# A selective scan in which GpSimd makes the drive of every fourth state from rows of B spread by a transfer

## The diff under test

`scan_inputs` evicts all 96 rows of its PSUM tile to float `cd` (before: 56), ahead of the bf16 eviction instead of behind it, and stores the float rows of B to a new DRAM tensor. In `selective_scan` the states 3, 7, 11 and 15 (`r == 3` of each turn) no longer have a `spread` on TensorE nor a `drives` on VectorE. The row of B for them comes by two transfers, 64 partitions each, into one new buffer `bb`, asked for once GpSimd has done with the buffer's last use. GpSimd multiplies it by `du`, right behind its product of the turn's first state, and the scan of the fourth state waits for that.

```diff
-        cd = ph.sb("cd", [D0 + ND, 2, L])
+        cd = ph.sb("cd", [96, 2, L])
...
                     if t == 0:
                         sp.wait_ge(s_cd, NP * (k + 1))
                         sp.dma_start(c_out[HB * k:HB * (k + 1), :], cd[0:HB, k % 2, :]).then_inc(s_c_out, 16)
+                        sp.dma_start(b32_out[HB * k:HB * (k + 1), :], cd[64:64 + HB, k % 2, :]).then_inc(s_c_out, 16)
...
                     for c, (at, w) in enumerate(parts):
                         m = NP * k + c
                         act.wait_ge(s_xdbl, m + 1)
+                        act.activation(cd[:, k % 2, at:at + w], bank(c)[:, 0:w], ACT.Copy).then_inc(s_cd, 1)
                         act.activation(bp[0][64:64 + HB, at:at + w], bank(c)[64:64 + HB, 0:w], ACT.Copy).then_inc(s_part0, 1)
-                        act.activation(cd[0:D0 + ND, k % 2, at:at + w], bank(c)[0:D0 + ND, 0:w], ACT.Copy).then_inc(s_cd, 1)
                         act.wait_ge(s_rest, m + 1)
                         act.activation(bp[1][64:64 + HB, at:at + w], rest[64:64 + HB, c % 2, 0:w],
                                        ACT.Copy).then_inc(s_part1, 1)
...
+def selective_scan(nc, u, dt_in, du_in, b_in, b32_in, c_in, params, sel, ident, y):
...
+    OWN = RING - 1
...
+        bb = ph.sb("bb", [128, HL])
...
+
+                def b_row(q):
+
+                    g, i = q // LOOPS, q % LOOPS
+                    k, t, h = thirds[g]
+                    if q:
+                        sp.wait_ge(s_bb_drive, q)
+                    for half in range(2):
+                        b = half if t == 2 else t
+                        src = b32_in[HB * k + NS * b + RING * i + OWN, HL * h:HL * (h + 1)]
+                        sp.dma_start(bb[64 * half:64 * half + 64, :], src.partition_broadcast(64)).then_inc(s_bb, 16)
 
...
@@ -755,6 +769,10 @@
                     j = KINDS * k + t
                     for s in range(NS):
                         c_row(g, s)
+                        if g == 0 and s == 0:
+                            b_row(0)
+                        if s % RING == 1 and NS * g + s >= RING:
+                            b_row((NS * g + s) // RING)
                         if g == 0 and s == RING - 1:
...
@@ -791,6 +810,10 @@
 
                             pool.wait_ge(s_gathered, n + 1)
                             pool.tensor_tensor(read[:, r, :], state[:, r, :], cb[:, r, :], ALU.mult).then_inc(s_product, 1)
+                            if r == 0:
+                                pool.wait_ge(s_bb, 32 * LOOPS * g + 32 * i + 32)
+                                pool.tensor_tensor(drive[:, OWN, :], bb[:, :],
+                                                   du[:, (KINDS * k + t) % 2, HL * h:HL * (h + 1)], ALU.mult).then_inc(s_bb_drive, 1)
 
...
-                    n = NS * g + RING * i + r
+                    n = OWN * LOOPS * g + OWN * i + r
 
                     pe.wait_ge(s_drive, n + 1)
                     for at, w in pieces:
@@ -835,16 +858,16 @@
                     pe.wait_ge(s_tile[j % 2][h], 48 * (j // 2 + 1))
                     if h == 0 and t == 0:
...
-                    for r in range(RING - 1):
+                    for r in range(OWN):
                         spread(g, 0, r)
                         if g:
                             for q in behind[r]:
                                 gather(g - 1, LOOPS - 1, q, stop=q == RING - 1)
-                    spread(g, 0, RING - 1)
                     skipped(g)
                     with pe.Fori(1, LOOPS) as i:
                         for r in range(RING):
-                            spread(g, i, r)
+                            if r < OWN:
+                                spread(g, i, r)
                             gather(g, i - 1, r)
                 for r in range(RING):
                     gather(len(thirds) - 1, LOOPS - 1, r, stop=r == RING - 1)
@@ -898,7 +921,7 @@
                 def drives(g, i, r):
 
...
-                    dve.wait_ge(s_b_spread, NS * g + RING * i + (r + 1))
...
                     dve.tensor_tensor(drive[:, r, :], b_ps, du[:, (KINDS * k + t) % 2, HL * h:HL * (h + 1)],
@@ -909,7 +932,10 @@
                     k, t, h = thirds[g]
                     n = NS * g + RING * i + r
                     dve.wait_ge(s_decay, n + 1)
-                    dve.wait_ge(s_drive, n + 2)
+                    if r < OWN:
+                        dve.wait_ge(s_drive, OWN * LOOPS * g + OWN * i + (r + 2))
+                    else:
+                        dve.wait_ge(s_bb_drive, LOOPS * g + i + 1)
 
                     dve.wait_ge(s_product, n + 1)
...
@@ -927,13 +953,15 @@
                     if g:
                         scan(g - 1, LOOPS - 1, RING - 1)
                     for r in range(1, RING):
-                        drives(g, 0, r)
+                        if r < OWN:
+                            drives(g, 0, r)
                         scan(g, 0, r - 1)
                     with dve.Fori(1, LOOPS) as i:
                         drives(g, i, 0)
                         scan(g, i - 1, RING - 1)
                         for r in range(1, RING):
-                            drives(g, i, r)
+                            if r < OWN:
+                                drives(g, i, r)
                             scan(g, i, r - 1)
                 scan(len(thirds) - 1, LOOPS - 1, RING - 1)
```

More of the change, by code:

```diff
@@ L472, in _, with scan_inputs @@
                         finish(n, [c])
-def scan_inputs(nc, u, w_x, w_dt, params, dt_out, du_out, b_out, c_out):
+def scan_inputs(nc, u, w_x, w_dt, params, dt_out, du_out, b_out, b32_out, c_out):
     HB = B * NS
@@ L537, in _ @@
                         sp.dma_start(ut[:, k % 2, :, :], u_v[k + 2]).then_inc(s_u[k % 2], 16)
-                sp.wait_ge(s_c_out, 16 * K)
+                sp.wait_ge(s_c_out, 32 * K)
                 sp.wait_ge(s_b_out, 48 * K)
@@ L590, in rows @@
                     if k >= 2:
-                        act.wait_ge(s_c_out, 16 * (k - 1))
+                        act.wait_ge(s_c_out, 32 * (k - 1))
                     if k:
@@ L677, in _ @@
                     soft(k, t)
-def selective_scan(nc, u, dt_in, du_in, b_in, c_in, params, sel, ident, y):
+def selective_scan(nc, u, dt_in, du_in, b_in, b32_in, c_in, params, sel, ident, y):
     HB = B * NS
@@ L700, in selective_scan @@
         drive, state, cb, read = (ph.sb(n, [128, RING, HL]) for n in ("drive", "state", "cb", "read"))
+        bb = ph.sb("bb", [128, HL])
         yt = ph.sb("yt", [128, 2, HL])
         ps = ph.psum("ps", [128, 8, 512])
-        (s_const, s_rate, s_skip, s_b_spread, s_drive, s_decay, s_state, s_carry, s_product, s_gathered, s_skipped,
+        (s_const, s_rate, s_skip, s_b_spread, s_drive, s_bb, s_bb_drive, s_decay, s_state, s_carry, s_product, s_gathered, s_skipped,
          s_y_taken) = (ph.sem(n) for n in (
-             "const rate skip b_spread drive decay state carry product gathered skipped y_taken").split())
+             "const rate skip b_spread drive bb bbdrive decay state carry product gathered skipped y_taken").split())
         s_pb, s_out = ([ph.sem(f"{n}{r}") for r in range(2)] for n in ("pb", "out"))
@@ L767, in _ @@
                                 sp.wait_ge(s_decay, TH * NS * j)
-                                sp.wait_ge(s_drive, TH * NS * j + 1)
+                                sp.wait_ge(s_drive, TH * OWN * LOOPS * j + 1)
+                                sp.wait_ge(s_bb_drive, TH * LOOPS * j)
                                 sp.wait_ge(s_skipped, TH * j)
@@ L772, in _ @@
                         if k:
-                            sp.wait_ge(s_b_spread, TH * NS * KINDS * k)
+                            sp.wait_ge(s_b_spread, TH * OWN * LOOPS * KINDS * k)
                         rows(k + 1)
@@ L900, in drives @@
                     k, t, h = thirds[g]
-                    dve.wait_ge(s_b_spread, NS * g + RING * i + (r + 1))
+                    dve.wait_ge(s_b_spread, OWN * LOOPS * g + OWN * i + (r + 1))
                     dve.wait_ge(s_state, NS * g + RING * i + (r + 1))
@@ L2849, in network @@
     dt, du = dram("dt", [K * KINDS, 128, L]), dram("du", [K * KINDS, 128, L])
-    b_rows, c_rows = dram("b_rows", [K, 3 * B * NS, L], BF16), dram("c_rows", [K * B * NS, L])
+    b_rows = dram("b_rows", [K, 3 * B * NS, L], BF16)
+    b32_rows, c_rows = dram("b32_rows", [K * B * NS, L]), dram("c_rows", [K * B * NS, L])
     conv_inputs(nc, xn, a["w_in"], a["params0"], a["ident"], u)
-    scan_inputs(nc, u, a["w_x"], a["w_dt"], a["params0"], dt, du, b_rows, c_rows)
-    selective_scan(nc, u, dt, du, b_rows, c_rows, a["params0"], a["one_hot"], a["ident"], y)
+    scan_inputs(nc, u, a["w_x"], a["w_dt"], a["params0"], dt, du, b_rows, b32_rows, c_rows)
+    selective_scan(nc, u, dt, du, b_rows, b32_rows, c_rows, a["params0"], a["one_hot"], a["ident"], y)
     norm_project(nc, y, a["norm_w"], a["norm_b"], a["w_out"], x0, x1)
```

## What the kernel has to compute

```python
x_dbl = einsum('bkdl,kcd->bkcl', xs, x_proj_weight)
dts, Bs, Cs = split(x_dbl, [R, R + N], axis=2)
dts = softplus(einsum('bkrl,kdr->bkdl', dts, dt_projs_weight) + dt_projs_bias)
A = -exp(A_logs)
def step(h, inp):
    u_t, dt_t, B_t, C_t = inp
    h = h * exp(dt_t[..., None] * A) + (dt_t * u_t)[..., None] * B_t[:, :, None, :]
    y_t = einsum('bkdn,bkn->bkd', h, C_t)
    return (h, y_t)
_, ys = lax.scan(step, h0, (u, dts, Bs, Cs))      # along L
ys = ys + Ds * u
```

## The kernel as it stood

| | us |
|---|---|
| median of three runs | 9226.28 |
| lowest, highest | 9221.01, 9229.33 |
| profiled execution, its time | 9226.6 |
| profiled execution, its span | 9224.8 |
| the scan stage, first GpSimd product to the end of the last (from 788.8) | about 1469 |
| GpSimd products in it (L793), busy | 1042.1, 146.5 idle just before them |
| GpSimd carry copies (L789), busy | 70.4, 510.2 idle just before them |
| VectorE drives (L904), busy | 552.1 |

### Its profile

The page is one execution under the profiler, slowest core; times in us unless marked ns, Lnnn a source line. Parts: engine busy times, 40 slices in busy tenths (PEclk is TensorE's granted clock), DMA queues, the critical chain, the costliest instruction groups (busy, mean ns, idle before and its releaser), DMA issues. The chain is left out here.

```text
span 9224.8 us, 122867 instructions
## 1 busy us (share of the span) xinstructions
PE 7596.3 (82%) x39156; PEld 3426.5 (37%) x39156; DVE 6840.0 (74%) x13876; ACT 4377.4 (47%) x8904; POOL 1593.4 (17%) x1376
## 2 busy tenths in 40 slices
PE   4955777776886899999999999953686999999994
PEld 2522333332544233333333333321365444444432
DVE  3868999998345688888888888839743666666662
ACT  0264333332323788888888888811032223232330
POOL 0004777775222000000000000004133000000000
PEclk9967999999986799999999999976885999999996
DMA  4146666666145011111011111041244434343415
GB/s 167 47 164 187 194 194 195 194 192 195 53 168 176 1 31 31 32 31 30 18 31 31 32 31 32 4 189 46 109 166 117 81 74 91 72 92 70 94 38 188
DMA packets 407149, 897.15 MB, mean 97 GB/s; under 512 B 139159, under 2 KB 243087, under 8 KB 379986
## 3 DMA queue, kind: packets, MB, share of 16 engines
q1 hardware_dynamic: 401394, 882.99, 33.5%
q10 hardware_dynamic: 5184, 7.08, 0.2%
HBM read 651.30 MB, written 238.57 MB: 96 GB/s over the span
## 5 line engine op out<-in xcount | busy, mean ns | idle before, releaser
L2381 DVE TENSOR_REDUCE at_nmax<-at_ps 128x1 f32<-128x464 f32 (+1 forms) x2160 | 1370.8, 635 | 320.1 <-PE at_ps L2205 309.8
L2310 ACT ACTIVATE at_junk<-at_ps,at_nmax 128x464 bf16<-128x464 f32 (+1 forms) x2160 | 1393.5, 645 | 367.8 <-DVE at_nmax L2381 338.8
L2355 DVE SCALAR_TENSOR_TENSOR at_w<-at_ps,at_e 128x464 f32<-128x464 f32 (+1 forms) x2160 | 1352.3, 628 | 22.3 <-PE at_ps L2205 21.6
L2306 ACT ACTIVATE at_e<-at_ps 128x464 f32<-128x464 f32 (+1 forms) x2160 | 1180.2, 547 | 118.9 <-PE at_ps L2205 115.8
L2739 ACT ACTIVATE at_w<-at_ps 128x768 f32<-128x768 f32 x648 | 524.9, 810 | 1344.0 <-PE at_ps L2668 1343.9
L793 POOL TENSOR_TENSOR ss_read<-ss_state,ss_cb 128x768 f32<-128x768 f32 x576 | 1042.1, 1809 | 146.5 <-DVE ss_state L920 109.9
L2776 DVE TENSOR_REDUCE at_nmax<-at_ps 128x1 f32<-128x384 f32 x1296 | 682.6, 554 | 399.4 <-PE at_ps L2642 341.1
L865 ACT ACTIVATE ss_ps<-ss_dt,ss_a_rate 128x768 f32<-128x768 f32 x576 | 521.3, 905 | 917.7 <-DVE ss_state L920 912.0
L2205 PE MATMUL at_ps<-at_ka,at_qa 96*128 96x464 bf16 (+1 forms) x2160 | 808.0, 374 | 100.2 <-ACT at_junk L2310 57.6
L828 PE MATMUL ss_ps<-ss_read,ss_idn 128*128 128x512 f32 (+1 forms) x2304 | 840.1, 489 | 34.3 <-POOL ss_read L793 34.3
L2205 PE MATMUL at_ps<-at_qa,at_ka 99*128 99x464 bf16 (+1 forms) x2160 | 787.4, 365 | 50.5 <-ACT at_e L2306 41.9
(11 more groups left out here) (229 smaller groups left out, 11137.1 us busy)
## 6 DMA issues: line engine op xcount, KB each, us to landing
ss_cb<-c_rows SPq DMA_DIRECT2D x1152, 192.0 KB, 3.4
split<-qk_p SPq DMA_DIRECT2D x72, 576.0 KB, 6.4
plain<-qk_y SPq DMA_DIRECT2D x24, 1152.0 KB, 4.2
at_rel<-rel_h SPq DMA_DIRECT2D x108, 216.0 KB
at_xs<-split SPq DMA_DIRECT2D x36, 576.0 KB
at_xs<-split SPq DMA_DIRECT2D x36, 432.0 KB
at_rel<-rel_w SPq DMA_DIRECT2D x72, 216.0 KB
gn_x<-x SPq DMA_DIRECT2D x6, 2304.0 KB, 16.3
```

The lines of the kernel that those rows point to most:

```text
L2306: act.activation(e[:, (NC * (tb + k) + c) % EB, 0:chunks[c][1]], bank(SCORE_B, tb + k, c), ACT.Exp).then_inc(s_keys_exped, 1)
L2310: act.activation(junk[:, (NC * (ta + k) + c) % NA, 0:chunks[c][1]], bank(SCORE_A, ta + k, c), ACT.Exp, bias=nmax[:, ta + k, c:c + 1], accu ...
L2355: dve.scalar_tensor_tensor(w[:, t % WB, part(c)], bank(GATE, t, c), 1.0, e[:, (NC * t + c) % EB, 0:chunks[c][1]], ALU.mult, ALU.mult, accu ...
L2381: dve.tensor_reduce(nmax[:, ta + k, c:c + 1], bank(SCORE_A, ta + k, c), AX.X, ALU.max, negate=True).then_inc(s_max_taken, 1)
```

## Expected

VectorE bounded the scan stage before; after, either engine bounds a third of the turns and GpSimd two thirds. Savings of 48 x 0.75 + 96 x 0.2 = 55 us, less 5 us for inputs, gave 9176 us, range 9115 to 9222.

## Timing with the edit

New time over old: 1.002, so close to no change.

The changed kernel takes 9243.03 us (median of 16 runs, 9227.33 to 9249.2) against 9223.08 us (16 runs, 9215.55 to 9233.82) of the kernel before: ratio 1.002, 95% interval 1.0012 to 1.0028. It is slower by 20 us, where 9176 and faster were forecast.

A forecast was written before the change was run, and what follows sets the result against it.

The forecast's parts named there:

- the prediction's sum: Scan stage: 48 turns saving 0.75 us each and 96 saving 0.2 us each, 55 us in all.
- VectorE bounds the stage, and one drive in four leaves it: Scan stage: without 144 of 576 drives, VectorE's four-step turn falls from 10.2 us by 0.85 to 9.35, the stage by 122.
- GpSimd bounds two thirds of the turns at 9.95 us: Scan stage, turns with copies: five products, four copies and losses between instructions leave a saving of only 0.1 to 0.3 us each.
- TensorE and the transfers keep room: Scan stage: the extra row raises their busy share from 0.65 to about 0.8, still leaving room.
- The inputs stage takes 5 us of the gain: Inputs stage: the later bf16 eviction delays VectorE's remainder at most 0.59 us in each of 20 chunks; 5 us taken back.
- The rival named in the prediction: Scan stage: GpSimd loses 0.2 us per instruction or awaits late B and C rows; turns 10.4 us, kernel 9240; slower 0.09.

## Afterwards

### Why the prediction was wrong

**The main cause.** The change did free VectorE, but the row of B that GpSimd now multiplies came late, and the prediction's sum has no term for that. The row has one buffer, so its transfer is asked for only after the buffer's last use and one product more. From then the two issues of a row of C ahead of it take 1.16 us, and both halves of the row are there a median of 4.8 us later: 6.0 us, where GpSimd wants it after three products, 5.8 us in the median and 5.3 at least. GpSimd stood still for it 93 times in 144, 68 us. With that row transferred once instead of every turn (the other 143 rows are left out, and every engine does all its work), the kernel took 9156.9 us instead of 9243.0, and the stage 1399.7 us instead of 1477.5, 78 us less. With TensorE's order at a piece's start altered in both, the difference is 90 us. With the row transferred every turn but into two buffers, asked for a turn earlier, the kernel took 9186.0 us. So of the 78 us 53 are the single buffer. The other 25 are put down to the load of the transfers, since rows of C then land late more often (GpSimd waits 30 us for them against 16); that part is argued, not isolated.

**VectorE bounds the stage, and one drive in four leaves it.** Right in mechanism and in the size of a turn: 144 drives are gone, and an undisturbed turn of three drives and four scans takes 9.19 or 9.43 us where it took 10.05 or 10.29, 0.86 less against the forecast 0.85. The 122 us a stage that this would give were not reached by any kernel. With the row transferred once and the order at a piece's start altered, the stage fell by 93 us (1466.9 to 1373.8), and VectorE still waited 25 us for spreads.

**GpSimd bounds two thirds of the turns at 9.95 us.** Wrong in size. The estimate gave it 0.05 to 0.1 us between instructions and 0.4 a turn; back to back it has no gap, 1.90 us from copy to copy, 9.4 us a turn with copies, between VectorE's 9.19 in a tile's first piece and 9.43 in the second. The Trainium skill, Perfetto Trace Analysis, section "GPSIMD Engine Instruction", calls the spans of GpSimd in a profile unreliable and has them timed from start to start; this trace bears out the advice: a copy and a product shown as 0.18 and 1.82 us repeat every 1.90. That error made the forecast less hopeful, not more, and it hid the real condition: where both engines need about 9.4 us a turn, neither has slack, and a wait on either is lost. It also makes the forecast's nearness to one kernel partly luck: with the row never late the stage fell by 67 us, where the sum had 55, because GpSimd's turn was taken too long and TensorE's order left out.

**TensorE and the transfers keep room.** This is the step that failed: it put the wait for the new row at nothing, and the row alone cost 78 us of stage against the 55 that the sum gained. The share was forecast nearly right (about 0.8, measured 0.87 and 0.88), but a busy share says nothing of when one row lands against when it is wanted. The same transfers added to the kernel before, with nobody reading the new row, left its stage at 1467.2 us and the kernel at 1.0008 of before (0.9999 to 1.0018). So the load is harmless where GpSimd is busy three quarters of the time, though GpSimd waited 10 us for rows of C there too; where it is full, 25 us are put down to it.

**TensorE's order.** Not foreseen: the same step gave TensorE room. At the start of a piece two gathers stand between the first two spreads, and the second of them waits for the second product of GpSimd's last turn. GpSimd now makes its drive, 1.8 us, just ahead of that product. So the second spread waits, and VectorE with it, once a piece (65 of its 90 us of waiting for spreads). This needs no late row: with the row transferred once 51 us of it remained. With one gather there the changed kernel took 1.0004 of before instead of 1.0020; with the row never late the same edit took 0.9892 instead of 0.9929. Moving every other spread ahead of its gather brought nothing (1.0027). It is a second cause, of 14 to 26 us as far as this edit removes it, and smaller while the row is late. A drive put elsewhere in GpSimd's order, or the row of B issued ahead of the row of C, was not tried.

**The inputs stage takes 5 us of the gain.** It took nothing: the first product starts at 788.6 us, before at 788.8.

**The sum.** From the 1373.8 us of the kernel with the row transferred once and one gather between the first two spreads, 90.1 for the late row and 13.6 for the order make the 1477.5 measured; taken in the other sequence they are 25.9 for the order and 77.8 for the row. The rival named in the prediction, turns of 10.4 us and 9240 us from lost time between instructions or rows that come late, is what happened, by its second half: the rows came late, and turns took 10.26 us on average. It had no term in the sum, and slower had a chance of 0.09. That the whole kernel lost 20 us and the stage 10.6 in the profiles is not settled; the code behind the stage scatters by 20 us between profiles.

### What to carry to other kernels

Before work is moved to an engine with slack, count its turn and the turn of the engine that it relieves: if they come out equal, both are critical, and a wait on either can be lost in full. A new operand that comes by transfer needs the time from the buffer's last use to its next to exceed everything between them: what stands ahead in the issuing queue, the issues, and the landing, the slow ones included. Where it doesn't, give it a second buffer, and judge this by times of single transfers, not by their busy share. Then look at what stands in order behind the later engine's results, as a spread behind two gathers did here.

### What the runs showed of the hardware

GpSimd's product and its drive took 1.81 us each for 128x768 floats in every kernel (medians 1808 to 1814 ns), whether it was busy three quarters of the time or nine tenths, and VectorE's steps kept their 0.85 and 1.7 us from start to start beside it. The Trainium skill, GPSIMD Engine Reference, section "Specifications", says that GpSimd's SBUF interfaces are shared with VectorE, with contention for VectorE's instructions in a 2-port mode or with two SBUF inputs. Here one of VectorE's two 128x768 inputs is in PSUM, and the traces show no slowing; no kernel here runs this stage with both in SBUF.

TensorE's granted clock was 1.00 (2.4 GHz) from 1000 to 2000 us in the kernel before, and 0.92 and 0.94, a mixture of 2.4 and 1.2 GHz, in the two halves of that stretch in the changed kernel. Over the whole stage TensorE's gathers waited 179.2 us for GpSimd's products there, against 34.3 before:

```profile
1000.00:1500.00 500.00, 387.38 (x1112) 179.19 (x1112) 456.26 (x339) 183.52 (x205) 446.21 (x370) 0.92 0.87 229
1500.00:2000.00 500.00, 385.47 (x1117) 178.21 (x1115) 457.43 (x341) 184.62 (x207) 448.31 (x372) 0.94 0.88 231
```

It does not rank with the times: the kernel with every spread moved ahead had 0.97 and 0.98 in the same stretches and was no faster than the changed one. The kernel with the row transferred once had 0.97 and 0.96, so the 78 us hold whatever the clock gave back there. What the clock alone costs here was not tried.
